# Products of two stacked nodes: two 64-row tiles of TensorE's array in place of one block-diagonal call

## The chip, the cores and the metric

One core of one Trainium2 chip runs the kernel. The metric is device time in microseconds (us): the median of three runs. A profile of one execution, with every engine's instructions in order of time, comes beside it. The engines are called PE (TensorE's matmuls), PEld (its weight loads), DVE (VectorE), ACT (ScalarE), POOL (GpSimd) and SP (SyncE, which issues DMAs).

## The reference

A graph network on 100,000 nodes of 64 features with 25,000 edges. The part that matters here is a network of four layers that every node goes through:

```python
h = jnp.concatenate([mi, mo, x], axis=1)
for W, b, g, be in ((W1, b1, g1, be1), (W2, b2, g2, be2), (W3, b3, g3, be3), (W4, b4, g4, be4)):
    h = jnp.tanh(_layer_norm(h @ W + b, g, be))
return h
```

`mi` and `mo` are sums over edges of weighted node rows, `x` is a layer norm of the input with a relu, and the first `W` has 192 rows, the others 64. Two edge convolutions with batch norms follow. All of it is in float32.

## The kernel before

The stages follow one another. A first one normalizes all nodes and makes their share of the first product (by `layer`, line 1204). A second goes over the edges and scatters their share into the table `y_tab`. Then comes the network, in the functions `m_turn` of each engine (lines 561, 772, 1059 and 1264); then two edge convolutions with a residual between them, and a last pass. Each engine has its program written out, and semaphores order them; no planner is at work. DMAs are issued by SP, the indirect ones by POOL.

The network works on 25 blocks of 128 x 32 nodes. A block is a tile of 128 partitions and 2048 columns, 32 nodes of 64 features on each partition, in four quarters `q` of 512 columns (eight nodes). A quarter fills one bank of PSUM. Two streams `u` of 13 and 12 blocks share the engines, each with four banks of its own. A turn has eight steps `k`: stream `k % 2` in layer `k // 2`. In a step each engine does the front half of one unit ("this") and the back half of the unit of the step before ("before", the other stream).

- PE, front: for layers 1 to 3, `layer`: for each quarter a bias product (three rows of ones by the bias in three bfloat16 parts, 512 columns), then four products of 128 columns. The stationary operand is a 128 x 128 piece of the transposed activations `h_t`: two nodes' 64 features stacked on the partitions, 128 nodes across. The moving operand is `w_blk`, 128 x 128, with the layer's 64 x 64 weights twice on the diagonal and zeros elsewhere. PE counts `m_z` up once a quarter.
- ACT, front: `m_z` releases the square of that quarter (line 1072), read from the bank.
- DVE, front: the sum of squares over each node's 64 columns (`reduce_sq`, line 761). POOL: after all four, a Newton root (`inv_std`).
- DVE, back: `scale` (line 768) multiplies each node by its root into `z_nrm`, and counts `m_zn`. DVE's order in a step is written out as reduce 0, scale 0, reduce 1, scale 1 and so on, where the reduction is of "this" and the scale of "before".
- PE, back, behind the products in PE's order: `four` (line 1200) transposes each quarter of `z_nrm` into the bank again, four calls of 128 columns, and counts `m_zt`.
- ACT, back, behind the squares: tanh with the layer's gain and shift into `h_t` (line 1078), which counts `m_h` and releases the next step's products.

Layer 0 has no product here (its sum is loaded from `y_tab`). After layer 3, `four` turns `h_t` back and DVE adds it to the input block (line 782).

Of the kernel before, what the change touches and what calls it, by code (L numbers as in the profile page):

```python
# [29 lines left out]
N, E, D = 100000, 25000, 64  # L30
# [6 lines left out]
W = GC * D  # L37
GT = 4
EG = ECOL // GT
Q = 4  # L40
# [21 lines left out]
def wait(eng, sem, value):  # L62

    if isinstance(value, int) and value <= 0:
        return
    eng.wait_ge(sem, value)


def past(n, k):

    return not isinstance(n, int) or n >= k


def exists(j, u):

    return not isinstance(j, int) or 0 <= j < STREAM[u]


def unit(k, j):

    k, j = (k, j) if k >= 0 else (k + STEPS, j - 1)
    return (k % 2, k // 2, j) if exists(j, k % 2) else None
# [12 lines left out]
def nth(l, j, q):  # L95

    return Q * LAYERS * j + Q * l + q + 1
# [58 lines left out]
def gnn_kernel(nc, x, src, dst, attr, ew, mlp, conv, out, y_tab, x1_tab, agg_tab):  # L156
    ctx = ExitStack()
    with ctx:
        def sb(name, shape, dt=F32):
            return ctx.enter_context(nc.sbuf_tensor(name, shape, dt))  # L160

        def sem(name):
            return ctx.enter_context(nc.semaphore(name))
# [7 lines left out]
        ones3 = sb("ones3", [3, 128], BF16)  # L171
# [10 lines left out]
        w_blk = sb("w_blk", [128, LAYERS, 128])  # L182
# [7 lines left out]
        b_row = sb("b_row", [3, LAYERS, GC, D], BF16)  # L190
# [47 lines left out]
        y_in, z_sq, z_nrm, h_t = (views[k] for k in ("y_in", "z_sq", "z_nrm", "h_t"))  # L238
# [42 lines left out]
        S = {name: sem(name) for name in names}  # L281
# [31 lines left out]
        def b8(ap):  # L313

            return ap.unsqueeze(2).to_broadcast([ap.shape[0], ap.shape[1], D])

        def cols(ap):
            return ap.rearrange("p (c d) -> p c d", d=D)
# [314 lines left out]
        def _(dve):  # L633
            v = nc.vector
# [128 lines left out]

            def scale(u, l, j, q):
                dve.wait_ge(S[f"m_rstd{u}"], LAYERS * j + l + 1)
                wait(dve, S[f"m_zt{u}"], nth(l, j, q) - Q)
                z = y_in[u][:, q * W:(q + 1) * W] if l == 0 else psum[4 * u + q][:, :]
                v.tensor_tensor(out=cols(z_nrm[u][:, q * W:(q + 1) * W]), in0=cols(z),  # L768
                                in1=b8(m_stat[:, u, 3, q * GC:(q + 1) * GC]), op=ALU.mult)\
                    .then_inc(S[f"m_zn{u}"], 1)  # L770

            def m_turn(j, jp):
                for k in range(STEPS):
                    u, l = k % 2, k // 2
                    if l == 0 and exists(j - 1, u):

                        for q in range(Q):
                            c = slice(q * W, (q + 1) * W)
                            dve.wait_ge(S[f"m_back{u}"], Q * (j - 1) + q + 1)
                            if q == 0:  # L780
                                dve.wait_ge(S[f"m_x{u}{1 - jp}"], 8 * j + 8 * jp - 16 + final(j - 1, u))
                            v.tensor_tensor(out=x_in[1 - jp][u][:, c], in0=psum[4 * u + q][:, :],
                                            in1=x_in[1 - jp][u][:, c], op=ALU.add).then_inc(S[f"m_out{u}"], 1)
                    this, before = unit(k, j), unit(k - 1, j)
                    for q in range(Q):
                        if this:
                            reduce_sq(*this, q)
                        if before:
                            scale(*before, q)
# [390 lines left out]
        def _(pe):  # L1180
            t_ = nc.tensor
# [15 lines left out]
            def four(bank, source, q):  # L1197

                for a in range(Q):
                    last = t_.transpose(bank[:, a * 128:(a + 1) * 128],  # L1200
                                        source[:, q * W + a * 128:q * W + (a + 1) * 128], ident[:, :])
                return last

            def layer(bank, source, l, q):

                t_.matmul(bank[:, :], ones3[:, :], b_row[:, l].rearrange("p c d -> p (c d)"), start=True, stop=False)  # L1206
                for a in range(Q):
                    last = t_.matmul(bank[:, a * 128:(a + 1) * 128],  # L1208
                                     source[:, q * W + a * 128:q * W + (a + 1) * 128], w_blk[:, l, :],
                                     start=False, stop=(a == Q - 1))  # L1210
                return last

            for m in range(NB):
                for q in range(Q + 1):
                    if q < Q:
                        pe.wait_ge(S["p_nrm"], Q * m + q + 1)
                        wait(pe, S["p_ht"], Q * (m - 1) + q + 1)
                        four(psum[q], pre_x[m % 3], q).then_inc(S["p_xt"], 1)
                    if q:
                        pe.wait_ge(S["p_ht"], Q * m + q)  # L1220
                        wait(pe, S["p_ze"], Q * (m - 1) + q)
                        layer(psum[4 + q - 1], pre_ht, 0, q - 1).then_inc(S["p_z"], 1)
# [41 lines left out]
            def m_turn(j, jp):  # L1264
                for k in range(STEPS):
                    u, l = k % 2, k // 2
                    bank = psum[4 * u:4 * u + 4]
                    if l == 0 and exists(j - 1, u):
                        for q in range(Q):
                            pe.wait_ge(S[f"m_h{u}"], nth(LAYERS - 1, j - 1, q))  # L1270
                            four(bank[q], h_t[u], q).then_inc(S[f"m_back{u}"], 1)
                    if l and exists(j, u):
                        for q in range(Q):
                            pe.wait_ge(S[f"m_h{u}"], nth(l - 1, j, q))
                            layer(bank[q], h_t[u], l, q).then_inc(S[f"m_z{u}"], 1)
                    before = unit(k - 1, j)
                    if before:
                        ub, lb, jb = before
                        for q in range(Q):
                            pe.wait_ge(S[f"m_zn{ub}"], nth(lb, jb, q))  # L1280
                            if lb == 0 and past(jb, 1):
                                pe.wait_ge(S[f"m_out{ub}"], Q * (jb - 1) + q + 1)
                            four(psum[4 * ub + q], z_nrm[ub], q).then_inc(S[f"m_zt{ub}"], 1)

            by_pairs(pe, TURNS, m_turn, ahead=3)

            for i in range(2):
# [83 lines left out]
                for m in range(NB):  # L1371
                    pe.wait_ge(S[f"d_in{m % 4}"], d_loads[i][m])
                    pairs = (D_PE if m < NB - 1 else LASTC) // 2
                    for j in range(pairs):
                        pair_ = d_slot[m % 4][:, j * 128:(j + 1) * 128]
                        last = t_.matmul(psum[0][:, 0:128], pair_, pair_, start=m == 0 and j == 0,  # L1376
                                         stop=m == NB - 1 and j == pairs - 1)
# [6 lines left out]
                last = t_.matmul(psum[1][:, 128:256], ones[:, :], bn_x[:, 1], start=True, stop=True)  # L1384
# [4 lines left out]
            for m in range(NB):  # L1389
                pe.wait_ge(S[f"f_in{m % 4}"], 48 * (m // 4 + 1) + (48 if m == NB - 1 else 0))  # L1390
                for q in range(Q):
                    bank, part = psum[4 * (m % 2) + q], slice(q * W, (q + 1) * W)
                    wait(pe, S["f_out"], Q * (m - 2) + q + 1)
                    t_.matmul(bank[:, :], ones3[:, :], t_row[:, 1].rearrange("p c d -> p (c d)"),
                              start=True, stop=False)
# [30 lines left out]
```

## Time and profile before

| | |
|---|---|
| median of three runs | 5430.17 us (5429.69 to 5431.26) |
| the profiled execution | 5430.31 us |
| its span, from the first to the last instruction | 5428.6 us |
| PE busy over the span | 3238.9 us (60%) |
| POOL / DVE / ACT busy | 3448.9 (64%) / 2913.3 (54%) / 1589.8 us (29%) |
| mean granted clock of TensorE | 0.693 of 2.4 GHz |

The busy shares are means over stages with different limits, and say little of any one of them. The granted clock has two levels, 1.00 (2.4 GHz) and 0.50 (1.2 GHz). In the rows of an order of time, the first number is the start in us from the span's start, the second the length; merged instructions have a count (x8); a bracket tells how long the engine stood idle before, and what released it. Ends of matmuls are modelled, and a float matmul appears as two loads and two matmuls.

### The profile page before, as it was taken

The numbers are of one execution on the slowest core, as the hardware profiler recorded it, in microseconds if no ns is written. First come the engines' busy times: TensorE is split into PE (matmuls) and PEld (weight loads), VectorE is DVE, ScalarE is ACT, GpSimd is POOL, SyncE is SP. The second block draws the span as 40 slices with busy tenths as digits, with TensorE's granted clock in tenths as the row PEclk, the third lists the DMA queues.
The fourth block names the chain that finished last, engine by engine and source line by source line (L and its number), as shares of the span: only waits on it lengthen the run. The fifth ranks groups of instructions, "written<-read, shape, count | busy, mean of one in ns | idle before, by whom it ended". The sixth has DMA issues, their size and how long they took to land.

```text
span 5428.6 us, 53392 instructions
## 1 busy us (share of the span) xinstructions
PE 3238.9 (60%) x14690; PEld 2199.3 (41%) x14690; DVE 2913.3 (54%) x5819; ACT 1589.8 (29%) x2921; POOL 3448.9 (64%) x3212
## 2 busy tenths in 40 slices
PE   5863433433327888886544444447666666666699
PEld 4642212221216666664333333336444444443443
DVE  8975555555535666664443444334555555555354
ACT  4521101101005555553333333322222222222200
POOL 8878888888873333333788888873666666666300
PEclk8876666666668888888555555557666666666799
DMA  5532222222224443331111111115333333333499
GB/s 171 190 80 16 17 16 17 16 16 16 16 14 169 154 153 147 125 143 73 19 18 19 19 18 19 19 16 215 73 73 73 73 73 73 73 73 73 168 422 390
DMA packets 464458, 481.10 MB, mean 89 GB/s; under 512 B 391164, under 2 KB 391664, under 8 KB 430544
## 3 DMA queue, kind: packets, MB, share of 16 engines
q1 hardware_dynamic: 73128, 412.30, 20.5%
q0 software_dynamic: 390400, 67.21, 12.5%
q8 instruction: 51, 0.84, 0.1%
q14 instruction: 71, 0.58, 0.0%
q10 hardware_dynamic: 808, 0.17, 0.0%
HBM read 295.54 MB, written 180.90 MB: 88 GB/s over the span
## 4 chain that ended last, share of the span: by engine, by line
PE 29%; POOL 12%; issue 10%; DVE 10%; DMA 6%; ACT 2%; POOLq 0%; DVEq 0%; ACTq 0%; SPq 0%
POOL e_buf L482 6%; PE bank L1208 5%; POOL agg_tab L488 5%; PE bank L1342 3%; PE bank L1356 3%; PE bank L1200 2%; PE bank L1357 2%; PE bank L1322 2%; PE bank L1319 2%; DVE area L768 2%; DMA e_buf<-x_tab,g_idx 2%; PE bank L1188 2%; PE bank L1206 2%; DVE m_stat L761 2%; PE bank L1376 1%
## 5 line engine op out<-in xcount | busy, mean ns | idle before, releaser
L488 POOL DMA_INDIRECT agg_tab<-v_buf,s_idx x400 | 819.0, 2048 | 424.9 <-issue 247.3
L503 POOL DMA_INDIRECT y_tab<-v_buf,to_i x400 | 808.4, 2021 | 152.8 <-issue 143.4
L1238 PE MATMUL bank<-blk,e_buf 125*64 125x500 f32 x800 | 292.8, 898 | 758.6 <-DVE e_buf L743 758.6
L482 POOL DMA_INDIRECT e_buf<-agg_tab,g_idx x400 | 498.8, 1247 | 190.8 <-issue 120.1
L497 POOL DMA_INDIRECT area<-in_x,end_i x400 | 535.8, 1340 | 127.5 <-issue 121.8
L482 POOL DMA_INDIRECT e_buf<-x_tab,g_idx x400 | 497.2, 1243 | 134.8 <-issue 104.0
L1314 PE MATMUL bank<-ident,e_buf 125*128 125x125 f32 x400 | 109.1, 427 | 758.6 <-DVE e_buf L867 469.2
L1238 PEld LDWEIGHTS bank<-blk,e_buf 125*64 125x64 f32 x800 | 89.7, 205 | 925.1 <-issue 844.6
L761 DVE TENSOR_REDUCE m_stat<-area 128x8 f32<-128x512 f32 x400 | 272.2, 681 | 338.2 <-ACT area L1072 330.8
L1200 PE MATMUL bank<-ident,area 128*128 128x128 f32 x2000 | 325.2, 315 | 211.5 <-DVE area L768 207.9
L538 POOL TENSOR_SCALAR m_stat<-m_stat 128x32 f32<-128x32 f32 (+1 forms) x400 | 92.9, 232 | 552.2 <-DVE m_stat L761 492.4
L993 ACT ACTIVATE v_buf<-bank 125x256 f32<-125x256 f32 (+1 forms) x300 | 135.0, 452 | 905.3 <-DMA y_tab<-v_buf,to_i 594.8
L1314 PEld LDWEIGHTS bank<-ident,e_buf 125*128 125x128 f32 x400 | 70.2, 216 | 803.5 <-DVE e_buf L867 499.2
L900 DVE TENSOR_REDUCE f_stat<-wide 128x16 f32<-128x1024 f32 x49 | 59.8, 1220 | 588.1 <-ACT wide L1134 588.1
L1208 PE MATMUL bank<-w_blk,area 128*128 128x128 f32 x2400 | 374.6, 303 | 0.0
L1200 PEld LDWEIGHTS bank<-ident,area 128*128 128x128 f32 x2000 | 262.3, 162 | 262.9 <-DVE area L768 155.7
L1208 PEld LDWEIGHTS bank<-w_blk,area 128*128 128x128 f32 x2400 | 314.9, 205 | 74.7 <-issue 74.7
L833 DVE TENSOR_REDUCE tiny<-e_buf 125x8 f32<-125x512 f32 x50 | 34.3, 686 | 570.8 <-DMA e_buf<-x_tab,g_idx 570.8
L1078 ACT ACTIVATE area<-bank,shift,gain 128x512 f32<-128x512 f32 x400 | 294.8, 778 | 131.0 <-PE bank L1200 125.6
L1342 PE MATMUL bank<-msg,same 125*125 125x64 f32 x1600 | 323.6, 386 | 0.0
L1342 PEld LDWEIGHTS bank<-msg,same 125*125 125x125 f32 x1600 | 311.8, 300 | 0.0
L1188 PE MATMUL bank<-ident,e_key 125*125 125x125 f32 x1600 | 293.3, 344 | 7.3 <-DVE bn_s L954 5.4
(188 smaller groups left out, 7072.2 us busy)
## 6 DMA issues: line engine op xcount, KB each, us to landing
agg_tab<-wide SPq DMA_DIRECT2D x52, 992.0 KB, 12.1
area<-y_tab SPq DMA_DIRECT2D x48, 1024.0 KB, 9.4
y_tab<-wide SPq DMA_DIRECT2D x24, 1024.0 KB
area<-in_x SPq DMA_DIRECT2D x24, 1024.0 KB, 8.2
x_tab<-area SPq DMA_DIRECT2D x24, 1024.0 KB, 4.2
blk<-agg_tab SPq DMA_DIRECT2D x24, 1024.0 KB, 7.4
blk<-x_tab SPq DMA_DIRECT2D x48, 512.0 KB, 4.1
blk<-agg_tab SPq DMA_DIRECT2D x48, 512.0 KB, 5.5
```

The source lines that it names most:

```text
L482: g.indirect_dma_start(out=rows[:, b, k, e, :], out_offset=None, in_=tab[0:N, :], in_offset=bass.IndirectOffsetOnAxis(ap=g_idx[:, b, e, k: ...
L488: g.indirect_dma_start(out=tab[:, :], out_offset=bass.IndirectOffsetOnAxis(ap=s_idx[:, b, e, k:k + 1], axis=0), in_=vals[:, b, k, e, :], i ...
L497: g.indirect_dma_start(out=area[0:P, (2 * t + e) * D:(2 * t + e + 1) * D], out_offset=None, in_=x[0:N, :], in_offset=bass.IndirectOffsetOn ...
L503: g.indirect_dma_start(out=y_tab[:, :], out_offset=bass.IndirectOffsetOnAxis(ap=to_i[:, e, t:t + 1], axis=0), in_=vals[:, t // GT % 2, t % ...
L761: v.tensor_reduce(out=m_stat[:, u, 0, q * GC:(q + 1) * GC], in_=cols(z_sq[u][:, q * W:(q + 1) * W]), axis=AX.X, op=ALU.add).then_inc(S[f"m ...
L1078: a.activation(h_t[u][:, q * W:(q + 1) * W], psum[4 * u + q][:, :], ACT.Tanh, bias=shift[:, l:l + 1], scale=gain[:, l:l + 1]).then_inc(S[f ...
L1188: return t_.matmul(bank[0:P, at_c:at_c + P], e_key[:, b, e, k:k + 1].to_broadcast([P, P]), idp, start=True, stop=True)
L1200: last = t_.transpose(bank[:, a * 128:(a + 1) * 128], source[:, q * W + a * 128:q * W + (a + 1) * 128], ident[:, :])
L1208: last = t_.matmul(bank[:, a * 128:(a + 1) * 128], source[:, q * W + a * 128:q * W + (a + 1) * 128], w_blk[:, l, :], start=False, stop=(a ...
L1238: last = t_.matmul(psum[2 + h][e * D:(e + 1) * D, 0:4 * P], hw[:, b, 2 * h + k, 1 - e, :], a_same[h][:, 2 * e + k, :], start=k == 0, stop= ...
L1314: last = t_.transpose(psum[2][:, k * P:(k + 1) * P], hw[:, b, k].rearrange("p e d -> p (e d)"), idp)
L1342: last = t_.matmul(psum[6][0:P, k * D:(k + 1) * D], same[:, b, k // 2 * 2 + j, k % 2 * P:(k % 2 + 1) * P], msg[:, b, k // 2 * 2 + j, :], s ...
```

## The change

For layers 1 to 3 the block-diagonal product gives way to `layer_half`, which takes two quarters and their two banks together. It first puts the bias into both banks. Then, for each of the eight 128-column pieces of the half, it multiplies the upper 64 partitions (one node) by the 64 x 64 weights into the first bank, and the lower 64 (the other node) into the second bank, 64 columns each. The even node columns of a half so stand in its first bank, the odd ones in its second.

PE waits for the tanh of the half's second quarter, and counts `m_z` up by two on the last product. `scale` writes its bank's nodes back to every second run of 64 columns of `z_nrm`, so that everything behind it finds the old order; for layers 1 to 3 the transposes of either quarter of a half wait for both scales, and a scale waits for both earlier transposes. Layer 0, the first stage's use of `layer` and all else stay.

```diff
-                wait(dve, S[f"m_zt{u}"], nth(l, j, q) - Q)
+                wait(dve, S[f"m_zt{u}"], nth(l, j, q // 2 * 2 + 1) - Q)
                 z = y_in[u][:, q * W:(q + 1) * W] if l == 0 else psum[4 * u + q][:, :]
-                v.tensor_tensor(out=cols(z_nrm[u][:, q * W:(q + 1) * W]), in0=cols(z),
+                every = z_nrm[u][:, q // 2 * 2 * W:(q // 2 + 1) * 2 * W].rearrange("p (c h d) -> p h c d", h=2, d=D)
+                to = cols(z_nrm[u][:, q * W:(q + 1) * W]) if l == 0 else every[:, q % 2]
+                v.tensor_tensor(out=to, in0=cols(z),
...
+            def layer_half(banks, source, l, f):
+
+                for bank in banks:
+                    t_.matmul(bank[:, :], ones3[:, :], b_row[:, l].rearrange("p c d -> p (c d)"), start=True,
+                              stop=False)
+                for a in range(2 * Q):
+                    for h in range(2):
+                        lanes = slice(h * D, (h + 1) * D)
+                        last = t_.matmul(banks[h][:, a * D:(a + 1) * D],
+                                         source[lanes, (2 * Q * f + a) * 128:(2 * Q * f + a + 1) * 128],
+                                         w_blk[lanes, l, lanes], start=False, stop=(a == 2 * Q - 1))
+                return last
...
-                        for q in range(Q):
-                            pe.wait_ge(S[f"m_h{u}"], nth(l - 1, j, q))
-                            layer(bank[q], h_t[u], l, q).then_inc(S[f"m_z{u}"], 1)
+                        for f in range(Q // 2):
+                            pe.wait_ge(S[f"m_h{u}"], nth(l - 1, j, 2 * f + 1))
+                            layer_half(bank[2 * f:2 * f + 2], h_t[u], l, f).then_inc(S[f"m_z{u}"], 2)
...
-                            pe.wait_ge(S[f"m_zn{ub}"], nth(lb, jb, q))
+                            pe.wait_ge(S[f"m_zn{ub}"], nth(lb, jb, q // 2 * 2 + 1 if lb else q))
```

## Rows read from the trace of the kernel before

**Rows 1.** The page: the span.

```profile
span 5428.6 us, 53392 instructions
```

**Rows 2.** Stretches: length, each engine's busy time, granted clock, DMA share, GB/s.

```profile
1654.00:2560.00 906.00, 759.23 (x4671) 591.74 (x4670) 554.17 (x885) 510.57 (x790) 284.49 (x1178) 0.88 0.37 137
```

**Rows 3.** PE in order of time: bias products that open two steps and a turn.

```profile
2001.17 0.60 PE L1206 MATMUL bank<-b_row,ones 3*128 3x512 bf16 x1
...
2013.90 0.39 PE L1206 MATMUL bank<-b_row,ones 3*128 3x512 bf16 x1
...
2073.87 0.60 PE L1206 MATMUL bank<-b_row,ones 3*128 3x512 bf16 x1
```

**Rows 4.** All engines in order of time, a step at clock 1.00.

```profile
2030.50 0.39 PE L1206 MATMUL bank<-b_row,ones 3*128 3x512 bf16 x1
2030.81 0.97 PEld L1208 LDWEIGHTS bank<-w_blk,area 128*128 128x128 f32 x8 [0.23 <-issue]
...
2031.59 0.19 PEld L1208 LDWEIGHTS bank<-w_blk,area 128*128 128x128 f32 x1
...
2031.91 0.38 PE L1206 MATMUL bank<-b_row,ones 3*128 3x512 bf16 x1
2032.01 0.60 ACT L1072 ACTIVATE area<-bank 128x512 f32<-128x512 f32 x1 [0.63 <-PE bank L1208]
...
2036.23 0.60 ACT L1072 ACTIVATE area<-bank 128x512 f32<-128x512 f32 x1 [0.81 <-DVE m_stat L761]
2036.86 0.69 DVE L761 TENSOR_REDUCE m_stat<-area 128x8 f32<-128x512 f32 x1
2037.46 0.68 DVE L768 TENSOR_TENSOR area<-bank,m_stat 128x512 f32<-128x512 f32 x1
...
2038.20 0.66 PE L1200 MATMUL bank<-ident,area 128*128 128x128 f32 x4 [0.67 <-DVE area L768]
2038.79 0.38 PE L1206 MATMUL bank<-b_row,ones 3*128 3x512 bf16 x1
```

**Rows 5.** PE and PEld in order of time, at clock 0.50.

```profile
2003.71 0.60 PE L1206 MATMUL bank<-b_row,ones 3*128 3x512 bf16 x1
2004.24 1.78 PEld L1208 LDWEIGHTS bank<-w_blk,area 128*128 128x128 f32 x8 [0.44 <-issue]
...
2072.83 1.11 PE L1200 MATMUL bank<-ident,area 128*128 128x128 f32 x4
```

**Rows 6.** PEld in order of time: loads for products of 64 moving columns, clock 1.00.

```profile
700.91 0.95 PEld L1247 LDWEIGHTS bank<-w_cen,e_buf 128*125 128x125 f32 x8 [1.08 <-issue]
```

**Rows 7.** Loads of two lines: count, shortest / median / longest ns, first and last start.

```profile
L1319 PEld LDWEIGHTS bank<-w_at,at_t x200: 178/281/331, 2578.3 to 5068.4; 12*125 12x125 f32 x100
...
L1342 PEld LDWEIGHTS bank<-msg,same x1600: 187/331/333, 2596.9 to 5095.8; 125*125 125x125 f32 x178
```

**Rows 8.** Line 1238 by itself, and two of its matmuls in order of time.

```profile
L1238 PE MATMUL bank<-blk,e_buf x800: 582/1041/1097, 350.0 to 1568.1; 125*64 125x500 f32 x160
...
770.40 1.11 PE L1238 MATMUL bank<-blk,e_buf 125*64 125x500 f32 x2 [16.49 <-DVE e_buf L743]
```

**Rows 9.** DVE's lines 880 and 883 by themselves, as in rows 7.

```profile
L880 DVE SCALAR_TENSOR_TENSOR dve_e<-bank,v_buf x100: 423/424/426, 2592.6 to 5090.9; 125x256 f32<-125x256 f32 x100
...
L883 DVE TENSOR_TENSOR msg<-dve_e x100: 424/425/494, 2593.1 to 5091.3; 125x256 f32<-125x256 f32 x100
```

**Rows 10.** Stretches, as in rows 2: of one turn, and of the first edge convolution.

```profile
1987.18:1994.01 6.83, 6.15 (x28) 5.22 (x27) 4.44 (x9) 4.96 (x8) 2.60 (x12) 0.50 0.24 97
1994.01:1997.42 3.41, 1.09 (x8) 0.62 (x6) 3.41 (x6) 0.40 (x2) 0.22 (x1) 1.00 0.00 0
1997.42:2011.07 13.65, 13.16 (x48) 9.62 (x49) 6.44 (x11) 4.72 (x7) 3.07 (x12) 0.50 0.67 230
...
2650.00:3600.00 950.00, 454.07 (x1887) 355.29 (x1886) 388.20 (x910) 296.88 (x648) 788.32 (x525) 0.53 0.18 19
```

**Rows 11.** PE in order of time, ahead of the fall at 1987.18.

```profile
1986.65 0.66 PE L1200 MATMUL bank<-ident,area 128*128 128x128 f32 x4 [2.57 <-DVE area L768]
```

## The prediction

> **What bounds the kernel now.** I read the page first, for the shares of the engines; then the stretches, to cut out the network; then the network's engines in order of time, at either level of TensorE's clock. The kernel is a chain of stages with different limits. The change touches only the network, some 906 us of the 5428.6 us span [rows 1], in which PE is busy 759 us at a granted clock of 0.88 [rows 2]. There the kernel runs in turns of eight steps over two streams; six steps have a product. By the code there are twelve turns with both streams and one with the first alone. The turn at 2001.17 takes 72.7 us: a first product step of 12.73 us and 60.0 us for the other five, 8.29 us each, and the two without a product [rows 3].
>
> The reader should see in the 8.29 us step (2030.50 to 2038.79) that PE's products are only part of a ring [rows 4]. The first bias product to the last square takes 5.73 us (four quarters of 1.41 us and 0.11 us of signal); square to reduction 0.63; reduction to scale 0.60, because DVE takes them in written order; scale to the transposes 0.74; four transposes to the next bias product 0.59. Sum 8.29. PE is short of work for 0.67 us of it. What comes after the last product (2.56 us) is as much on the path as the product.
>
> A second thing to see is the level of the clock. In this stage PE goes between 2.4 GHz (1.00) and 1.2 GHz (0.50); at the lower one a quarter takes 2.54 us (2001.17 to 2003.71) instead of 1.41 [rows 3, 5].
>
> **The change, part by part.**
>
> *The products.* A float product of a 128-column tile is two weight loads and two matmuls. Eight of each make a quarter; the loads start 0.111 us apart, (2031.59 - 2030.81) / 7 [rows 4], about 0.21 us at the lower level, (1.78 - 0.33) / 7 [rows 5, 7]. After the change the matmul streams 64 columns instead of 128, but there are twice as many of them and each has its own load of 128 columns. The trace has a product with 64 moving columns: line 1247, whose eight loads take 0.95 us, where those of line 1208, with 128, take 0.97 [rows 4, 6]: 0.109 us apart. So the load sets the pace, and halving the stream gains nothing. Nor does halving the rows make a load shorter: one of 12 rows (line 1319) takes 178 to 331 ns, one of 125 rows (line 1342) 187 to 331 at the median [rows 7]. What is left is whether the two row tiles load and multiply at one time. No row tile stands in the trace. The nearest rows are line 1238's two column tiles: two matmuls, of 1.04 us at the median, start together and are over in 1.11 us [rows 8]. From below, then: 16 pairs for a half at 0.111 us, what the two quarters cost before. From above: 32 loads one by one, 3.55 us. I take the lower, as the tiles of line 1238 do overlap.
>
> The Trainium skill (TensorEngine Tiling (Array Packing), Theoretical Speedup) promises up to 2x for a contraction of 64 or less. By that rule a pair would take an estimated 0.056 us; line 1247's rows speak against it here, as the load is not shortened.
>
> *The bias products and the changes of shape.* A 512-column bias streams 0.21 us (its rows differ by 0.60 - 0.39 between the levels). From its start to the first product 0.32 us pass, 0.53 at the lower level, and behind the last product about 0.19 (1.41 - 0.32 - 0.89), lower 0.33 (2.54 - 0.53 - 8 x 0.21) [rows 4, 5]. A half now has two bias products back to back and one such way in and out instead of two. Half: 0.21 + 0.32 + 16 x 0.111 + 0.19 = 2.50 us (two quarters: 2.82); lower level 0.42 + 0.53 + 16 x 0.21 + 0.33 = 4.64. So PE itself gains 0.64 us a step. The longer program (75 product steps x 32 = 2,400 more matmuls) I cost at nothing; the bound is the serial rival.
>
> *The signals by halves.* This is the price. Both banks of a half end together, so the squares of quarters 2 and 3 are released at the end of the second half. Behind that stand, in DVE's order, reduce 2, scale 2, reduce 3, scale 3, and only then may PE transpose quarters 2 and 3 (it waits for the odd one). ACT's tanh, and the next step's products, are behind these transposes in PE's order. The new tail: 0.11 + square and signal 0.63 + three DVE starts 0.60 apart, 1.80 + scale and signal 0.74 + eight transposes 0.59 + 4 x 0.109 = 1.03; together 4.31 us. The cycle is 2 x 2.50 + 4.31 = 9.31 us against 8.29: +1.02 at the upper level. Lower: the transposes 1.04 (2072.83 to 2073.87) + 4 x 0.21 = 1.88 [rows 3, 5], tail 5.16, cycle 14.44 us. In the first product step of a turn the scaled unit is still of layer 0, by quarters: 13.60. The step after the last layer ends about a tanh later, 0.75 us a turn. The waits of scale on earlier transposes were met a step before: nothing.
>
> *The scattered write of scale.* Runs of 64 elements at twice the distance. Nearest: line 880 reads such runs from PSUM in 424 ns, line 883 contiguous ones in 425 [rows 9]. I take nothing; if the write cost double, 1.2 us a step, 72 us in all. DMAs, SP and POOL are not moved.
>
> *The clock.* At the upper level PE now ends its second half at 5.0, has transposed quarters 0 and 1 by about 6.1, and waits until 8.3 for scale 3: 2.2 us, instead of 0.67. In the turn of before the level fell at 1987.18 after PE had stood for 2.57 us between transposes, and it stayed at 0.50 from 1997.42 to 2011.07 though PE was busy 13.16 of 13.65 us [rows 10, 11]. A stage with waits between 64-column products, 2650 to 3600, ran at 0.53 [rows 10]. In the new step at the lower level PE still waits 1.5 us (from 11.1 to 12.6), and its products occupy half of what they did. So I expect the lower level in most product steps, and take five of six; the transposes at the turn's end give the upper one back for a while, as at 1994.01 [rows 10].
>
> **The sum.** A turn: first step 13.60 - 12.73 = +0.87; four of the other five 4 x (14.44 - 8.29) = +24.6; one at the upper level +1.02; +0.75. Together 27.2 us, times 12 = 327; the last turn, one stream with three products: 3 x (2 x 4.64 - 4 x 1.41) = 11. So +338 us on the profiled execution's own 5430.31 us (span 5428.6, 1.7 around it; median of the runs 5430.17): 5770 us.
>
> **The rivals.**
>
> *The clock holds as it did.* For it: the stage's mean is 0.88 now, with waits of 0.67 us in the step [rows 2, 4]. Against: the 2.2 us wait. Time: 12 x (0.87 + 5 x 1.02 + 0.75) = +81, 5511. With every step at the lower level 12 x 32.4 + 11 = +400, 5830; mixtures lie between.
>
> *The two tiles run one after the other* (or the tiles are not formed: the change does not do what it says). For it: nowhere does the trace show a steady stream closer than one load and one product in 0.109 us. Against: the column tiles of [rows 8]. A half is 0.21 + 0.32 + 32 x 0.111 + 0.19 = 4.27 us, lower 8.00; cycles 12.85 and 21.16. With the clock as before 12 x (7.6 + 5 x 4.56 + 0.75) + 9 = +383, 5813; with the lower level throughout 12 x (7.6 + 5 x 12.87 + 0.75) + 31 = +904, 6334.
>
> *Faster: a tile of half the rows also loads in half the time*, 0.056 us a pair. A half is then 1.61 us and the cycle 7.53; a turn loses 5 x 0.76, and 12.73 - 10.24 in its first step, and gains 0.75: -66 us, 5364. It decides from a pair of 0.079 us down, where 2 x (0.72 + 16 x 0.079) + 4.31 = 8.29. Against: lines 1247 and 1319; and with the lower level (11.08) even this is +146, 5576. The 2x of the Trainium skill (TensorEngine Tiling (Array Packing), Theoretical Speedup) is this rival.
>
> **How the numbers follow.** Tiles together and mostly the lower level: 0.45. Tiles together and the clock mostly as before: 0.20 (5500 to 5560). One after the other: 0.27, spread over 5813 to 6334. Half-time loads with the upper level: 0.05. No difference: 0.03. Predicted 5770; on its own the likeliest reaches from 5650 to 5850. The range 5490 to 6250 leaves out the faster and equal cases and the worst third of the serial one, about 0.17; the scattered write's bound lies in it. This kernel's runs agree within 0.03%, so 0.2% (11 us) can be told from no change. Faster 0.05, same 0.03, slower 0.92.
>
> **What would show it.** Tiles together: two loads and two matmuls of the product line start within a few hundredths of a us, and a half lasts 2.5 us at 1.00; serial: 4.3. Signals: squares come in pairs, PE waits some 2 us for scale behind eight transposes. Clock: a mean of the stage well below 0.88, near 0.6. Stage: some 340 us longer, all others as before. The prediction is wrong if the loads of a tile start 0.056 us apart, if the clock stays at 1.00 through waits of 2 us, or if scale takes over 0.7 us.

## The result, and the profile after

| | before | after |
|---|---|---|
| median | 5430.43 us (5429.69 to 5431.26, 4 runs) | 5801.05 us (5795.63 to 5809.13, 4 runs) |
| ratio to before | | 1.068, 95% interval 1.067 to 1.070 |
| span of the profiled execution | 5428.6 us | 5807.4 us |
| mean granted clock of the span | 0.693 | 0.633 |

The changed kernel is slower by 371 us. The page's first lines and the stretch of the network's twelve full turns, from the first bias product of the first to that of the thirteenth:

```profile
span 5807.4 us, 58152 instructions
...
PE 3572.5 (62%) x17090; PEld 2487.3 (43%) x17090; DVE 2901.9 (50%) x5819; ACT 1592.6 (27%) x2921; POOL 3450.9 (59%) x3212
```

```profile
1647.16:2879.38 1232.22, 1066.33 (x6818) 857.19 (x6817) 532.19 (x860) 498.27 (x764) 275.43 (x1149) 0.55 0.27 99
```

The same twelve turns of before:

```profile
1647.30:2499.93 852.63, 732.99 (x4513) 569.68 (x4512) 538.00 (x860) 494.56 (x764) 275.43 (x1149) 0.89 0.38 142
```

The twelve turns take 379.6 us more, the span 378.8 us: the loss lies here. DVE, ACT and POOL work as long as before; the clock has gone from 0.89 to 0.55. One turn of the changed kernel on PE, from its first product step (an idle time ahead of an instruction is in brackets):

```profile
2162.68 1.03 PE L1209 MATMUL bank<-b_row,ones 3*128 3x512 bf16 x2
...
2175.70 0.60 PE L1209 MATMUL bank<-b_row,ones 3*128 3x512 bf16 x2
...
2178.17 0.60 PE L1209 MATMUL bank<-b_row,ones 3*128 3x512 bf16 x2
...
2181.44 1.74 PE L1202 MATMUL bank<-ident,area 128*128 128x128 f32 x8 [0.74 <-DVE area L770]
...
2185.81 1.03 PE L1209 MATMUL bank<-b_row,ones 3*128 3x512 bf16 x2
...
2200.13 1.03 PE L1209 MATMUL bank<-b_row,ones 3*128 3x512 bf16 x2
2201.09 3.68 PE L1214 MATMUL bank<-w_blk,area 64*128 64x64 f32 x32
2204.70 1.03 PE L1209 MATMUL bank<-b_row,ones 3*128 3x512 bf16 x2
...
2212.55 1.97 PE L1202 MATMUL bank<-ident,area 128*128 128x128 f32 x8 [1.31 <-DVE area L770]
...
2265.35 1.03 PE L1209 MATMUL bank<-b_row,ones 3*128 3x512 bf16 x2
```

At clock 1.00 a half lasts 2.47 us (2175.70 to 2178.17), at 0.50 4.57 us (2200.13 to 2204.70). The steps of this turn are 13.02, 10.11 and then 14.32 us, where the turn of before had 12.73 and then 8.29 [rows 3, 4]. The stretches of the clock in that turn:

```profile
2174.90:2181.73 6.83, 6.00 (x76) 4.66 (x76) 2.97 (x6) 3.60 (x6) 2.82 (x12) 1.00 0.84 275
2181.73:2256.82 75.09, 63.87 (x389) 51.73 (x388) 29.44 (x48) 29.30 (x46) 16.23 (x70) 0.50 0.18 73
```

It falls at 2181.73, behind two halves of products and a wait of 0.74 us, and stays down for 75 us, through the steps without a product too. The tail of a step at 0.50, on ACT and DVE:

```profile
2209.39 1.09 ACT L1074 ACTIVATE area<-bank 128x512 f32<-128x512 f32 x2 [3.49 <-PE bank L1214]
...
2210.02 0.69 DVE L761 TENSOR_REDUCE m_stat<-area 128x8 f32<-128x512 f32 x1 [2.10 <-ACT area L1074]
...
2210.62 0.68 DVE L770 TENSOR_TENSOR area<-bank,m_stat 128x512 f32<-128x512 f32 x1
2211.22 0.68 DVE L761 TENSOR_REDUCE m_stat<-area 128x8 f32<-128x512 f32 x1
2211.81 0.68 DVE L770 TENSOR_TENSOR area<-bank,m_stat 128x512 f32<-128x512 f32 x1
```

The squares come in pairs; reduce 2, scale 2, reduce 3 and scale 3 follow, and only then, at 2212.55, the eight transposes of the half. Scale takes 0.68 us with its scattered write, as it did without [rows 4].

### The profile page after: what moved, and what is told of

It reads as the page before. It is cut to its first block, busy times and chain, and to the rows that moved or that the text cites. A ratio compares the mean times of both kernels' runs of the same rounds, so it can differ in the third digit from the quotient of the medians.

```text
span 5807.4 us, 58152 instructions
## 1 busy us (share of the span) xinstructions
PE 3572.5 (62%) x17090; PEld 2487.3 (43%) x17090; DVE 2901.9 (50%) x5819; ACT 1592.6 (27%) x2921; POOL 3450.9 (59%) x3212
## 4 chain that ended last, share of the span: by engine, by line
PE 33%; POOL 11%; DVE 10%; issue 9%; DMA 6%; ACT 2%; DVEq 0%; ACTq 0%; POOLq 0%; SPq 0%
PE bank L1214 9%; POOL e_buf L482 6%; POOL agg_tab L488 4%; PE bank L1202 4%; PE bank L1357 3%; PE bank L1371 3%; DVE area L770 2%; PE bank L1209 2%; PE bank L1372 2%; PE bank L1337 2%; PE bank L1334 2%; DMA agg_tab<-v_buf,s_idx 2%; DVE m_stat L761 2%; DMA out<-blk 1%; PE bank L1190 1%
## 5 line engine op out<-in xcount | busy, mean ns | idle before, releaser
L1202 PE MATMUL bank<-ident,area 128*128 128x128 f32 x2000 | 464.0, 410 | 261.2 <-DVE area L770 250.9
L1214 PEld LDWEIGHTS bank<-w_blk,area 64*128 64x128 f32 x4800 | 494.8, 311 | 115.5 <-issue 115.5
L1214 PE MATMUL bank<-w_blk,area 64*128 64x64 f32 x4800 | 522.1, 404 | 0.0
L1202 PEld LDWEIGHTS bank<-ident,area 128*128 128x128 f32 x2000 | 376.1, 215 | 329.7 <-DVE area L770 208.2
L1080 ACT ACTIVATE area<-bank,shift,gain 128x512 f32<-128x512 f32 x400 | 310.1, 777 | 269.6 <-PE bank L1202 257.1
L1074 ACT ACTIVATE area<-bank 128x512 f32<-128x512 f32 x300 | 162.8, 595 | 506.4 <-PE bank L1214 506.4
```

The costliest lines, as they stand in the source:

```text
L1080: a.activation(h_t[u][:, q * W:(q + 1) * W], psum[4 * u + q][:, :], ACT.Tanh, bias=shift[:, l:l + 1], scale=gain[:, l:l + 1]).then_inc(S[f ...
L1202: last = t_.transpose(bank[:, a * 128:(a + 1) * 128], source[:, q * W + a * 128:q * W + (a + 1) * 128], ident[:, :])
L1214: last = t_.matmul(banks[h][:, a * D:(a + 1) * D], source[lanes, (2 * Q * f + a) * 128:(2 * Q * f + a + 1) * 128], w_blk[lanes, l, lanes], ...
```

## The experiments

Two things had changed in a step at once: what PE streams (64 columns of half the rows), and when it waits. Theory A is that of the prediction: PE's longer wait takes the clock down. Theory B: the products of little stream do it. All times beside their own runs of the kernel before; the clock and the length of the twelve turns are read from the stretch of each kernel's profile, as above. The last column is a step behind a turn's first, with the clock at 1.00 throughout.

| kernel | time, us | ratio to before (95%) | 12 turns, us | clock there | step at 1.00, us |
|---|---|---|---|---|---|
| before | 5430 to 5433 | | 852.63 | 0.89 | 8.29 |
| changed | 5801.05 | 1.068 (1.067 to 1.070) | 1232.22 | 0.55 | none whole |
| block-diagonal, signals by halves | 5608.57 | 1.032 (1.031 to 1.034) | 1033.97 | 0.84 | 9.91 |
| tiles, 128 columns streamed | 5586.01 | 1.029 (1.027 to 1.031) | 1002.09 | 0.83 | 9.33 |
| tiles, early scales | 5538.56 | 1.021 (1.019 to 1.022) | 947.74 | 0.69 | none whole |
| tiles, 128 columns, early scales | 5392.16 | 0.993 (0.992 to 0.995) | 813.17 | 0.93 | 8.05 |
| before with early scales | 5384.47 | 0.992 (0.991 to 0.993) | 797.29 | 0.92 | 8.06 |
| tiles, 32 columns streamed | 5817.57 | 1.072 (1.070 to 1.074) | 1241.29 | 0.55 | none whole |
| tiles, one after the other in the program | 6236.09 | 1.148 (1.147 to 1.150) | 1646.32 | 0.53 | none whole |

**Signals by halves without the tiles.** The old product and the old order of `z_nrm`; all waits as in the changed kernel.

```diff
-                to = cols(z_nrm[u][:, q * W:(q + 1) * W]) if l == 0 else every[:, q % 2]
+                to = cols(z_nrm[u][:, q * W:(q + 1) * W]) if l == 0 else cols(z_nrm[u][:, q * W:(q + 1) * W])
...
-                            layer_half(bank[2 * f:2 * f + 2], h_t[u], l, f).then_inc(S[f"m_z{u}"], 2)
+                            layer(bank[2 * f], h_t[u], l, 2 * f)
+                            layer(bank[2 * f + 1], h_t[u], l, 2 * f + 1).then_inc(S[f"m_z{u}"], 2)
```

> The block-diagonal product of before, two quarters after one another, but with the signals and waits by halves of the changed kernel; z_nrm is written in the old order. Both theories: a half lasts 2.82 us at clock 1.00, so the step is 5.64 + 4.31 = 9.95 us there. Theory A (PE's longer wait in each step, some 2.2 us, takes the clock down): most product steps at 0.50, 2 x 5.08 + 5.16 = 15.3 us each, time about 5840 us. Theory B (the half-empty array of the 64-row, 64-column products takes it down, the wait alone does not): the clock stays as before in these steps, 9.95 us each, time about 5560 to 5580 us.

Measured 5608.57 us, some 30 us above theory B's range and far from theory A's 5840. The twelve turns, and a step of PE at 1.00:

```profile
1645.14:2679.11 1033.97, 804.58 (x4513) 622.69 (x4513) 530.42 (x860) 484.35 (x764) 275.60 (x1149) 0.84 0.32 117
```

```profile
2099.96 1.09 PE L1202 MATMUL bank<-ident,area 128*128 128x128 f32 x8 [0.39 <-DVE area L770]
2102.77 1.09 PE L1202 MATMUL bank<-ident,area 128*128 128x128 f32 x8 [1.72 <-DVE area L770]
...
2109.87 1.09 PE L1202 MATMUL bank<-ident,area 128*128 128x128 f32 x8 [0.39 <-DVE area L770]
2112.68 1.97 PE L1202 MATMUL bank<-ident,area 128*128 128x128 f32 x8 [1.72 <-DVE area L770]
```

The eight transposes at 2099.96 and those at 2109.87 stand 9.91 us apart, as the ring of halves had it (9.95). PE waits 0.39 + 1.72 = 2.1 us in a step, and the clock still stands at 0.84 over the turns. It does fall at times, as by 2112.68: of the 48 steps from the second to the fifth of each turn, 26 last 9.9 us and the others 10.8 to 13.0, where all 48 of the kernel before last 8.3. The turns are 181 us longer, of the changed kernel's 380: some 97 us if every one of the 60 later steps took the 1.62 us by which the ring at 1.00 is longer, and the rest by the clock. Theory A alone is refuted: the same wait with the old product leaves the clock at 0.84, not at 0.55.

**The tiles with 128 columns streamed.** The zeros beside the weights in `w_blk` go along and are added to the neighbouring 64 columns of the bank; the sums are the same.

```diff
-                        last = t_.matmul(banks[h][:, a * D:(a + 1) * D],
+                        lo = a - h if 0 <= a - h and a - h + 2 <= 2 * Q else a
+                        wide_ = lo + 2 <= 2 * Q and (h == 0 or a > 0)
+                        to = slice(lo * D, (lo + 2) * D) if wide_ else slice(a * D, (a + 1) * D)
+                        last = t_.matmul(banks[h][:, to],
...
-                                         w_blk[lanes, l, lanes], start=False, stop=(a == 2 * Q - 1))
+                                         w_blk[lanes, l, :] if wide_ else w_blk[lanes, l, lanes],
+                                         start=False, stop=(a == 2 * Q - 1))
```

> The changed kernel, but 14 of the 16 products of a half stream 128 columns instead of 64: the 64 of the weights and the 64 zeros beside them, which are added to the neighbouring columns of the bank. Sums, loads and signals stay. Both theories: a half at clock 1.00 still lasts about 2.5 us, since the load sets the pace. Theory A (the wait takes the clock down): as the changed kernel, 14.3 us a step, 5800 us. Theory B (the little streamed takes it down): the clock stays at 1.00 in most product steps, 9.3 us each, time about 5510 to 5530 us.

Measured 5586.01 us. The twelve turns and a step at 1.00, each with its clock, and that step on PE:

```profile
1645.32:2647.41 1002.09, 763.44 (x6818) 604.41 (x6817) 530.32 (x860) 486.04 (x764) 275.51 (x1149) 0.83 0.33 122
...
2590.68:2600.01 9.33, 7.22 (x86) 5.66 (x85) 4.95 (x8) 5.07 (x9) 2.83 (x13) 1.00 0.01 2
```

```profile
2590.68 0.60 PE L1209 MATMUL bank<-b_row,ones 3*128 3x512 bf16 x2
2591.21 2.06 PE L1217 MATMUL bank<-w_blk,area 64*128 64x128 f32 x32
2593.20 0.60 PE L1209 MATMUL bank<-b_row,ones 3*128 3x512 bf16 x2
...
2596.46 1.09 PE L1202 MATMUL bank<-ident,area 128*128 128x128 f32 x8 [0.68 <-DVE area L770]
2598.98 1.09 PE L1202 MATMUL bank<-ident,area 128*128 128x128 f32 x8 [1.43 <-DVE area L770]
2600.01 0.60 PE L1209 MATMUL bank<-b_row,ones 3*128 3x512 bf16 x2
```

This is the step that the prediction had worked out for a clock that holds: 9.33 us (9.31), two waits of 2.1 us together, at 1.00. Twice the columns cost a half 0.05 us (2.52 instead of 2.47) and save 215 us of the kernel, with sums, loads and signals untouched. The time lies above theory B's 5510 to 5530: of the 48 steps counted as above, 18 last 9.33 us, and most of the others 10.9, in which the clock falls for a while. So the waits do count.

**Early scales.** DVE takes the scales ahead of what the second half of the products releases.

```diff
-                    for q in range(Q):
-                        if this:
+                    for what, q in [('r', 0), ('r', 1), ('s', 0), ('s', 1), ('s', 2), ('s', 3), ('r', 2), ('r', 3)]:
+                        if what == "r" and this:
                             reduce_sq(*this, q)
-                        if before:
+                        if what == "s" and before:
                             scale(*before, q)
```

> The changed kernel with DVE's order in a step as reduce 0, 1, scale 0 to 3, reduce 2, 3. Both theories: the scales no longer stand behind the squares of the second half, so PE's wait nearly goes and the step at clock 1.00 is about 8.0 us (POOL's root of 4.25 us and six DVE starts of 0.6 us between a reduce 3 and the next). At 0.50 PE is the limit: two halves of 4.6 and 16 transposes of 0.21 us, 12.7 us. Theory A (the wait takes the clock down): it holds, about 5430 to 5450 us. Theory B (the half-empty array does): most steps at 0.50, about 5720 us.

Measured 5538.56 us, between the two. PE, one step and the start of the next:

```profile
2051.27 0.60 PE L1209 MATMUL bank<-b_row,ones 3*128 3x512 bf16 x2
2051.80 2.00 PE L1214 MATMUL bank<-w_blk,area 64*128 64x64 f32 x32
2053.73 0.60 PE L1209 MATMUL bank<-b_row,ones 3*128 3x512 bf16 x2
2054.26 3.52 PE L1214 MATMUL bank<-w_blk,area 64*128 64x64 f32 x32
2057.71 3.68 PE L1202 MATMUL bank<-ident,area 128*128 128x128 f32 x16
2061.32 0.60 PE L1209 MATMUL bank<-b_row,ones 3*128 3x512 bf16 x2
```

No bracket stands here: PE waits for nothing in the step, and yet the second half's products take 3.52 us instead of 2.00. The clock falls among the products of 64 columns themselves, and behind the sixteen transposes, without a gap, it is back for the next step. Of the 72 product steps of the twelve turns, 48 slow down in the second half like this, 14 are at 0.50 in both halves, and 10 keep 1.00 in both. It is not always back: in this stretch of two steps the clock is low nearly throughout, though PE is busy for all of it and sixteen transposes lie between the steps (the numbers are the stretch's length, then busy time and count of PE, PEld, DVE, ACT and POOL, and the clock):

```profile
1684.98:1710.00 25.02, 25.02 (x169) 20.88 (x169) 9.90 (x16) 9.98 (x17) 5.11 (x22) 0.51 0.00 1
```

That is theory B's mechanism at its plainest; what theory B had wrong is that the level would stay down in most steps.

**Both.** The wide stream and the early scales together.

> The wide stream and the early scales together: the tiles and the signals by halves stay, the little streamed and most of PE's wait go. If these two are what made the changed kernel slow, the clock holds about as in the kernel before (0.88 in the stage), the step is about 8.0 us at 1.00 and the time 5415 to 5445 us. If the tiles themselves take the clock down (half the rows of the array), the clock stays below 0.8 and the time above 5480 us.

Measured 5392.16 us, below the range. The clock and one step:

```profile
1646.45:2459.62 813.17, 666.50 (x6817) 534.21 (x6817) 528.07 (x860) 474.97 (x765) 270.00 (x1151) 0.93 0.41 150
```

```profile
2015.17 2.29 PE L1202 MATMUL bank<-ident,area 128*128 128x128 f32 x16 [0.83 <-DVE area L770]
...
2023.22 2.29 PE L1202 MATMUL bank<-ident,area 128*128 128x128 f32 x16 [0.73 <-DVE area L770]
```

The step is 8.05 us, and the clock 0.93: half the rows of the array in each tile do not take it down. The four kernels with tiles now make a square:

| clock over the twelve turns; time, us | late scales | early scales |
|---|---|---|
| 64 columns streamed | 0.55; 5801 | 0.69; 5539 |
| 128 columns streamed | 0.83; 5586 | 0.93; 5392 |

For the clock the stream counts more (0.24 to 0.28, against 0.10 to 0.14 for the order). For the time the late scales count more (194 to 262 us, against 146 to 215 for the stream), as they also make the ring longer: 9.33 us a step instead of 8.05 at clock 1.00, some 77 us over 60 steps. Each of the two edits alone leaves a loss; both together turn 6.8% slower into 0.7% faster.

**The kernel before with early scales** (reduce 0, 1, scale 0, 1, reduce 2, scale 2, 3, reduce 3; no tiles).

> The kernel before, block-diagonal and signalled by quarters, with DVE's order in a step as reduce 0, 1, scale 0, 1, reduce 2, scale 2, 3, reduce 3. If the tail behind the last square is what the step pays for, scale 3 no longer stands behind it and the step at clock 1.00 falls from 8.29 to about 7.95 us (the ring of POOL's root, 4.25 us, and six DVE starts), 60 steps: 5400 to 5415 us. If something else sets the step, no difference, 5430 us.

Measured 5384.47 us, better than forecast. A step on DVE and POOL:

```profile
2061.44 0.39 PE L1206 MATMUL bank<-b_row,ones 3*128 3x512 bf16 x1
2061.58 0.22 POOL L538 TENSOR_SCALAR m_stat<-m_stat 128x32 f32<-128x32 f32 x1 [3.90 <-DVE m_stat L761]
...
2065.78 1.29 DVE L768 TENSOR_TENSOR area<-bank,m_stat 128x512 f32<-128x512 f32 x2
...
2068.77 0.67 DVE L761 TENSOR_REDUCE m_stat<-area 128x8 f32<-128x512 f32 x1
...
2069.50 0.39 PE L1206 MATMUL bank<-b_row,ones 3*128 3x512 bf16 x1
```

The new ring goes from POOL's root (2061.58 to 2065.78, 4.2 us) over six DVE instructions to the end of reduce 3 at 2069.44 and back: 8.06 us. So the tail behind the last square was what the step of 8.29 us paid for. These 0.23 us make only some 14 us over 60 steps, of the 55 us by which the twelve turns are shorter (852.63 to 797.29). Most of the rest lies in the first product step of each turn: 7.9 to 9.0 us here (2045.51 to 2053.38 ahead of the step shown), 8.3 to 13.1 before, in part at 0.50, as at 2001.17 [rows 5, 10]. With the tiles the same ring gives the same step, and no gain of the tiles is left to see: the two versions' intervals overlap, and all five times with the tiles (5387 to 5399 us) lie above the five without (5372 to 5386), by 8 us at the median. The stretches of 813 and 797 us overstate this, as they come from the slowest of the one five and the fastest of the other.

**32 columns streamed.**

```diff
-                        last = t_.matmul(banks[h][:, a * D:(a + 1) * D],
+                        last = t_.matmul(banks[h][:, a * D:a * D + 32],
...
-                                         w_blk[lanes, l, lanes], start=False, stop=(a == 2 * Q - 1))
+                                         w_blk[lanes, l, h * D:h * D + 32], start=False, stop=(a == 2 * Q - 1))
```

> The changed kernel streaming 32 instead of 64 columns in each product, which leaves out half of every node's output columns (they keep the bias alone). If the load sets the pace, a half lasts as long as in the changed kernel, 4.57 us at 0.50, and the step 14.3 us; the clock, with still less streamed, is at 0.50 in nearly all product steps: 5800 to 5840 us. If the stream sets it, the 16 pairs take half the time, a half 2.9 us and a step 11 us: about 5600 us.

Measured 5817.57 us. Its halves at 0.50:

```profile
2200.96 1.03 PE L1209 MATMUL bank<-b_row,ones 3*128 3x512 bf16 x2
2201.92 3.62 PE L1214 MATMUL bank<-w_blk,area 64*128 64x32 f32 x32
2205.47 1.03 PE L1209 MATMUL bank<-b_row,ones 3*128 3x512 bf16 x2
```

4.51 us a half against 4.57: half the stream saves 0.06 us. The stream does not set the pace. What is left is the load of the stationary operand.

**The tiles one after the other in the program.**

```diff
-                for a in range(2 * Q):
-                    for h in range(2):
+                for h in range(2):
+                    for a in range(2 * Q):
```

> The changed kernel with the loops exchanged: the eight products of the upper tile first, then the eight of the lower. If PE runs the two tiles together whatever the order of the program (as line 1238 of before, whose tiles also come one after the other): no difference from the changed kernel, 5800 us. If the tiles overlap only as far as neighbours in the program: a half lasts 0.42 + 0.53 + 32 x 0.21 + 0.33 = 8.0 us at 0.50 and a step 21.2 us, time 6250 to 6340 us.

Measured 6236.09 us, a little below the range of the second case. Products of line 1214 alone, in three stretches of one half (busy time and count of PE, then of PEld):

```profile
2096.55:2099.17 2.62, 2.61 (x12) 2.62 (x13) 0.50 0.00 0
2099.18:2099.98 0.80, 0.80 (x9) 0.80 (x9) 0.50 0.00 0
2099.99:2102.60 2.61, 2.61 (x16) 2.61 (x14) 0.50 0.00 0
```

For 2.6 us the upper tile loads alone, some 0.2 us each; then for 0.8 us both run, at twice the density; then the lower alone. The tiles overlap by some four instruction pairs on either side of the change of tile, no further. Line 1238's overlap [rows 8] can have been of that kind, as its tiles come in blocks of four; no run tests it. The half lasts 7.2 us (step 19.5 us), a little less than the 8.0 of the strict order.

## Why the prediction was right, and where it was not

**The products: right.** Two loads and two matmuls of the two tiles start together, and a half takes 2.47 us at 1.00 (forecast 2.50) and 4.57 at 0.50 (4.64). The pair of the changed kernel:

```profile
2176.23 0.19 PEld L1214 LDWEIGHTS bank<-w_blk,area 64*128 64x128 f32 x2 [0.42 <-issue]
2176.23 0.33 PE L1214 MATMUL bank<-w_blk,area 64*128 64x64 f32 x2
```

Both loads are done in 0.19 us, the length of one before [rows 4]. That the stream does not set the pace is shown by 32, 64 and 128 columns: halves of 4.51 and 4.57 us at 0.50, of 2.47 and 2.52 at 1.00. That the load does is the reading of the rows that is left: a tile alone starts a load and a product every 0.21 us at 0.50, and two tiles by turns start two in that time. Against the block-diagonal call the products themselves gain nothing (a half is 2.47 us instead of 2.82 by its bias products, as forecast): the tiles do run together, but there are twice as many loads, each as long as the whole array's. The Trainium skill (TensorEngine Tiling (Array Packing), Theoretical Speedup) has up to 2x for a dimension of 64 or less. Against the same tiles in two blocks much of it comes, 3.68 us instead of 6.29 for the products of a half at 0.50; against the one full call that stood here before, none.

**The signals by halves: right.** Shown twice at 1.00, in kernels other than the changed one: 9.91 us with the block-diagonal product (9.95 expected), 9.33 with tiles (9.31). In the changed kernel at 0.50 14.32 us (14.44). The scattered write costs nothing, as taken.

**The clock: right in size, wrong in cause.** The step that failed is the one that laid the fall to PE's wait of 2.2 us. With that wait and the old product the clock kept 0.84; with next to no wait within a step and the products of 64 columns it fell to 0.50, or stood there, in 62 of 72 product steps; in the changed kernel itself it fell behind a wait of 0.74 us. The prediction's own sign of being wrong, a clock that stays at 1.00 through waits of 2 us, came in the steps of 9.91 and 9.33 us. What did most to the clock is that the tiles stream 64 columns in a time that the stream does not set; the wait adds to it, and the two together (0.55) do more than either alone. Why the hardware lowers the clock for such products no run shows. The prediction had the halved products only as a second reason, so that its size came out is in part luck; and its range, from 5490 us, would have held the kernel with the clock as before too (5500 to 5560).

**The sum.** 27.2 us a turn were forecast, and (1232.22 - 852.63) / 12 = 31.6 measured. Two terms were too small. The step for which the upper level was taken is 10.11 us in the turn shown, as the clock falls within it (forecast 9.31). And behind the fifth product step 36.58 us pass to the next turn (2228.77 to 2265.35, where 2228.77 is 2200.13 + 2 x 14.32), where 26.8 + 6.15 + 0.75 = 33.7 were forecast: the lower level lasts into the steps without a product, which had partly run at 1.00. The first step and those of 14.32 us were a little shorter than forecast, 0.9 us together. The remaining 1.65 us come from the turn that the forecast started from: it took 72.7 us, and the mean of the twelve is 852.63 / 12 = 71.05. The last turn, with one stream, grew by 6.2 us instead of 11, from its first bias product (2499.93 before, 2879.38 after) to the next stage:

```profile
2552.10 1.11 PE L1188 MATMUL bank<-ident,e_key 125*125 125x125 f32 x8 [0.99 <-issue]
```

```profile
2937.75 1.11 PE L1190 MATMUL bank<-ident,e_key 125*125 125x125 f32 x8 [0.99 <-issue]
```

The stages behind it were 6.9 us shorter in the profiled execution, so that the span shows nothing of it. In all the span grew by 379 us and the median by 371, where 338 were forecast: 5801 and 5770.

**The rivals.** The clock that holds is nearest in the kernel with the wide stream, which needed that edit, and even there it holds in only some of the steps. The serial tiles exist, but by the order of the program, not by the array. The half-time load is refuted: a pair takes 0.11 us at 1.00, not 0.056.

## What to carry to other kernels

With a stationary operand that was new in each call, a product of 32 to 128 columns took about the same time here whatever it streamed. Splitting it into two row tiles doubled the calls and bought nothing against one block-diagonal call; and the tiles overlapped throughout only where their calls alternate in the program. Before splitting a signal into coarser ones, follow what stands behind the last one in the written order of the next engine: here moving the scales forward took some 45 us off the kernel before, and the tiles took off nothing that can be seen. Work that streams fewer columns in the same time can cost the clock, as it did here: compare the granted clock of the stage, not the busy share, before and after.

## What the runs showed of the hardware

The clock went down with no wait of PE at all, among alternating products of 64 rows and 64 columns (2054.26 in the early scales), and over two such steps it stood at 0.51 with PE busy for 25.02 of 25.02 us. When the same products streamed 128 columns, half of them zeros, it stood at 1.00 through waits of 2.1 us in some steps (2590.68) and not in others, with a mean of 0.83. Of two row tiles whose calls stand in two blocks, only some four pairs of a load and a product at the seam ran together: 6.29 us for the 32 at 0.50, against 3.68 us when they alternate.
